# A graph layer with routed experts on one core: the nodes' reciprocal roots computed on VectorE

## What was changed

ScalarE's square root of a node tile's variance and VectorE's reciprocal of it go. VectorE computes `1/sqrt(var + eps)` itself: a half of the sum, a first guess from its bits as an integer, and three Newton steps of two instructions each. The roots of the first norm, on raw rows and batches, stay on ScalarE.

```diff
+ROOT_BITS = float(0x5F3759DF - (1 << 22) - (1 << 31))
...
-        sd = sb("sd", [P, 1])
+        sd = sb("sd", [P, 3])
...
-            def node_root(n):
-                act.wait_ge(s_mv, n + 1)
-                root(sd[:, :], mv[:, 1:2]).then_inc(s_sd, 1)
-
...
                 elif kind == "x2":
-                    node_root(key[0])
                     node_norm(key[0])
...
                 link(dve.bn_stats(st6[:, :], row[:, 0:D]))
-                dve.bn_aggr(mv[:, :], st6[:, :]).then_inc(s_mv, 1)
+                link(dve.bn_aggr(mv[:, :], st6[:, :]))
                 link.mark(dve.tensor_scalar(row[:, X_ID:X_ID + 1], pid, float(n * P), None, ALU.add))
-                dve.wait_ge(s_sd, n + 1)
-                link(dve.reciprocal(row[:, X_RSTD:X_RSTD + 1], sd[:, :]))
+                half, near, step = sd[:, 0:1], sd[:, 1:2], sd[:, 2:3]
+                link(dve.tensor_scalar(half, mv[:, 1:2], EPS, 0.5, ALU.add, ALU.mult))
+                link(dve.tensor_scalar(near.bitcast(I32), half.bitcast(I32), -0.5, ROOT_BITS, ALU.mult, ALU.add))
+                for to in (near, near, row[:, X_RSTD:X_RSTD + 1]):
+                    link(dve.scalar_tensor_tensor(out=step, in0=near, scalar=half, in1=near, op0=ALU.mult,
+                                                  op1=ALU.mult))
+                    link(dve.scalar_tensor_tensor(out=to, in0=step, scalar=-1.5, in1=near, op0=ALU.add,
+                                                  op1=ALU.mult))
                 link(dve.scalar_tensor_tensor(out=row[:, X_NMR:X_NMR + 1], in0=mv[:, 0:1], scalar=-1.0,
                                               in1=row[:, X_RSTD:X_RSTD + 1], op0=ALU.mult, op1=ALU.mult))
                 dve.sem_inc(s_stat, 1)
```

More of the change, by code:

```diff
@@ L393, in gnn_moe_kernel @@
         s_xt = [sem(f"s_xt{u}") for u in range(XBUFS)]
-        s_n1, s_x2, s_mv, s_sd, s_stat, s_h, s_tr, s_hTs, s_log, s_ls, s_exp, s_choice, s_rank, s_route = (
-            sem(q) for q in ("s_n1", "s_x2", "s_mv", "s_sd", "s_stat", "s_h", "s_tr", "s_hTs", "s_log", "s_ls", "s_exp", "s_choice",
+        s_n1, s_x2, s_stat, s_h, s_tr, s_hTs, s_log, s_ls, s_exp, s_choice, s_rank, s_route = (
+            sem(q) for q in ("s_n1", "s_x2", "s_stat", "s_h", "s_tr", "s_hTs", "s_log", "s_ls", "s_exp", "s_choice",
                              "s_rank", "s_route"))
```

## The computation

```python
x = x + _L0_gnn_ref(_layernorm(x), src, dst, edge_weight, W, b)
#   agg = segment_sum(features[src] * edge_weight[:, None], dst);  agg @ W.T + b
x = x + _L0_ffn_ref(_layernorm(x)[None], gate_w, gate_b, w1, b1, w2, b2)[0]
#   probs = softmax(x @ gate_w + gate_b); idx = argmax; pos = rank of the token in its expert
#   y = (relu(x @ w1[idx] + b1[idx]) @ w2[idx] + b2[idx]) * prob * (pos < capacity)
# _layernorm: (x - mean) / sqrt(var + 1e-5)
```

## Where the time went without the edit

| quantity | value |
|---|---|
| time, median of 3 runs | 2482.06 us (2480.7 to 2483.14) |
| profiled execution, own time | 2481.74 us |
| its span | 2479.8 us, mean granted clock 0.851 |
| PE busy | 1830.4 us (74%) |
| POOL (GpSimd) busy | 1789.1 us (72%) |
| DVE (VectorE) busy | 1165.0 us (47%), 5806 instructions |
| ACT (ScalarE) busy | 1096.7 us (44%), 2563 instructions |
| chain that ended last | POOL 60%, issue 22%, PE 7%, DVE 5%, ACT 4% |

### One profiled run, no edit

How to read it: one execution, slowest core, us unless ns; L and a number is a source line. 1 busy time by engine, 2 the same in 40 slices (tenths; PEclk the granted TensorE clock), 3 DMA queues, 4 the chain that set the end, 5 groups by cost and what they waited for, 6 DMA issues and landing times.

```text
span 2479.8 us, 35435 instructions
## 1 busy us (share of the span) xinstructions
PE 1830.4 (74%) x9798; PEld 1189.3 (48%) x9798; DVE 1165.0 (47%) x5806; ACT 1096.7 (44%) x2563; POOL 1789.1 (72%) x1873
## 2 busy tenths in 40 slices
PE   2334466666888898877787778777888887886797
PEld 1112233333555565544554455444555554553697
DVE  7767443334454554444444444444444444443341
ACT  6667523333454554443433444343544454443343
POOL 6677777777777677777777777777777777776661
PEclk9999975556988899887987888888988998897899
DMA  6566433335454564435445454545455455545475
GB/s 226 186 209 200 122 105 114 114 111 190 155 155 130 165 194 120 151 115 190 119 130 173 119 190 126 178 119 167 147 184 157 136 172 191 185 140 170 175 263 212
DMA packets 139884, 397.05 MB, mean 160 GB/s; under 512 B 36197, under 2 KB 62821, under 8 KB 129046
## 3 DMA queue, kind: packets, MB, share of 16 engines
q0 software_dynamic: 89712, 244.29, 33.1%
q1 hardware_dynamic: 46276, 137.66, 15.9%
q10 hardware_dynamic: 3698, 12.80, 1.4%
HBM read 498.88 MB, written 42.89 MB: 218 GB/s over the span
## 4 chain that ended last, share of the span: by engine, by line
POOL 60%; issue 22%; PE 7%; DVE 5%; ACT 4%; DMA 1%; SPq 0%; DVEq 0%; POOLq 0%; ACTq 0%
POOL msg L611 56%; POOL rows_by_expert L639 4%; ACT msg L725 3%; PE ps L970 3%; DVE wsl L1126 3%; PE ps L958 2%; PE ps L869 1%; DVE wsl L1129 1%; DMA rows_by_expert<-xrow,slot_i 1%; ACT wsl L691 0%; DMA hin<-rows_by_expert 0%; ACT pairs L734 0%; SPq L569 0%; DVE aggT L1044 0%; DVE aggT L1040 0%
## 5 line engine op out<-in xcount | busy, mean ns | idle before, releaser
L611 POOL DMA_INDIRECT msg<-normed,src_sb x1462 | 1393.7, 953 | 458.2 <-issue 445.3
L860 PE MATMUL ps<-msg,onehot 128*32 128x256 f32 x3332 | 437.1, 506 | 224.6 <-DMA msg<-normed,src_sb 200.3
L1167 DVE TENSOR_TENSOR aggT<-aggT,ps 128x192 f32 x294 | 104.7, 356 | 883.6 <-PE ps L869 858.6
L970 PE MATMUL ps<-wsl,hmid 128*128 128x256 f32 x1680 | 400.1, 393 | 1.4 <-ACT hmid L781 1.4
L734 ACT COPY pairs<-ps 128x256 f32<-128x256 f32 x294 | 111.4, 379 | 615.9 <-PE ps L860 615.1
L869 PE MATMUL ps<-shift,pairs 128*128 128x96 f32 x1176 | 237.5, 334 | 180.4 <-ACT pairs L734 180.4
L970 PEld LDWEIGHTS ps<-wsl,hmid 128*128 128x128 f32 x1680 | 322.2, 197 | 71.2 <-issue 29.2
L940 PE MATMUL ps<-wsl,hTf 128*128 128x512 f32 x680 | 353.0, 667 | 0.0
L860 PEld LDWEIGHTS ps<-msg,onehot 128*32 128x32 f32 x3332 | 139.9, 128 | 405.4 <-DMA msg<-normed,src_sb 250.7
L869 PEld LDWEIGHTS ps<-shift,pairs 128*128 128x128 f32 x1176 | 191.9, 231 | 247.1 <-ACT pairs L734 243.3
L781 ACT ACTIVATE hmid<-ps,wsl 128x128 f32<-128x128 f32 x840 | 230.6, 381 | 134.9 <-PE ps L958 70.3
(11 more groups left out here) (128 smaller groups left out, 2291.5 us busy)
## 6 DMA issues: line engine op xcount, KB each, us to landing
wsl<-in_wsecond SPq DMA_DIRECT2D x105, 1152.0 KB
wsl<-in_wfirst SPq DMA_DIRECT2D x105, 1028.0 KB
msg<-normed,src_sb POOLq DMA_INDIRECT x1462
xrow<-in_x SPq DMA_DIRECT2D x97, 128.0 KB, 2.4
wsl<-in_x SPq DMA_DIRECT2D x24, 512.0 KB, 4.2
normed<-wsl ACTq DMA_DIRECT2D x24, 512.0 KB, 3.1
hin<-rows_by_expert SPq DMA_DIRECT2D x89, 130.0 KB
msg<-in_x,src_sb POOLq DMA_INDIRECT x204
```

The lines of the kernel that those rows point to most:

```text
L611: pool.indirect_dma_start(out=msg[:, m + j, :], out_offset=None, in_=x if t < RAW else ln_dram, in_offset=bass.IndirectOffsetOnAxis(ap=src ...
L860: last = nc.tensor.matmul(ps[h * QWIN:(h + 1) * QWIN, t % 2, 0:D], onehot[:, j, :], msg[:, j, :], start=i == 0, stop=i == QUARTERS[q][h] - 1)
L970: last = nc.tensor.matmul(ps[:, Y, 0:D], hmid[:, c, :], w2_at(v % 2)[:, c, :], start=c == 0, stop=c == FC - 1)
L1167: dve.tensor_tensor(columns, columns, ps[:, t % 2, D:D + KD * TWIN].rearrange("p (k c) -> p k c", k=KD), ALU.add).then_inc(s_added, 1)
```

## A guess before measuring

The prediction took GpSimd's queue to bound the node step, and the last nodes' chain and TensorE's expert layers to set the end. Its terms were summed as 2482 less about 2.5 us, giving 2479.5 us, range 2472 to 2485.

## On the chip

Slower: a run takes 0.92% more time than it did.

The changed kernel takes 2502.03 us (median of 4, 2500.49 to 2504.63) against 2481.38 us (median of 4, 2474.03 to 2483.14): ratio 1.0092, 95% interval 1.0076 to 1.0108 (the two medians alone give 1.0083, inside the interval). By the medians it is 20.65 us slower. Its traced execution took 2501.27 us, span 2499.3 us.

The account below looks back on a forecast made before the run.

Parts of the forecast that it names:

- GpSimd's queue bounds the kernel around the change: Node step: GpSimd's queue bounds, not ScalarE or VectorE; 1462 gathers of 953 ns, one every 1.25 us.
- ScalarE and VectorE are under half busy, so nothing of it shows under the gathers: Node steps under the gathers: the changed ScalarE and VectorE time was claimed not to show, both engines being under half busy.
- About 245 us of table loads go: ScalarE: 97 loads of 1.28 us at the root and nearly all 97 at the exponential go, about 245 us.
- The Newton steps replace 150 us of waiting: VectorE: about 130 us of added instructions stand in place of about 150 us of waiting for the root.
- One small instruction every 0.19 us: VectorE's chain per node: one dependent small instruction every 0.19 us, so eight take 1.5 us.
- 1.2 us or more are gained at the end: Last nodes, after the gathers: the scatter that waited for the routing comes about 1.2 us earlier.
- up to 1 us: Last two nodes: their exponentials may give back up to 1 us more.
- 0 to 4 us: Gather waits of 11.6 us: may shrink by 0 to 4 us, as pair copies no longer stand behind table loads.
- The strongest way to slower: TensorE's clock low, the gathers' waits doubled, 2492 us: Aggregate's additions and one-hot matrices held back at low TensorE clock; gather waits twice 11.6 us, about 2492 us; slower: 0.08.

## Looking back

### Why the prediction was wrong

It said 2479.5 us, in a range of 2472 to 2485 us, and gave slower a chance of 0.08; the change costs 20.65 us.

The main cause: the reciprocal root stands on a way that TensorE waits for, and the change made that way 1.26 us longer per node. From the end of the variance to the start of ScalarE's normalisation it took 0.81 us before and 2.07 us after, in the rounds at 795 and 791 us. From about 640 to 900 us the kernel catches up, with a node for every two thirds of a tile of edges and an expert's first layer in each round, and TensorE has no slack (busy for 228 of these 260 us before): ScalarE's copies of the layer stand in its queue behind the normalisation, and from 640 to 920 us TensorE waited 45.1 us for them in 13 rounds, against 28.9 us. The gathers, which set the pace of the whole kernel, waited 34.7 us for TensorE against 11.6 us, and the last gather started 22.3 us later. The waits for the copies are 16.2 us of it; some of the rest may be TensorE's granted clock, 0.85 against 0.88 in 640 to 860 us, which no run separates. Keeping ScalarE's root for nodes 0 to 35 alone brought the time back to 2479.27 us, against 2479.34 us for the kernel before beside it.

- *GpSimd's queue bounds the kernel around the change.* Right for most of the run (one gather in 1.25 us where nothing else is queued, one in 1.35 us over the 1970 us with scatters and stores). The exception was in the row that it read: 11.6 us of gather waits between 500 and 1000 us said that somewhere TensorE was already the slower one, and all of them lie between 750 and 900 us. Another 1.3 us of wait, before 340 us, it left out.
- *ScalarE and VectorE are under half busy, so nothing of it shows under the gathers.* This is the step that failed. The busy share over the run (47% and 44%) says nothing of one chain inside a round, so the longer way was put at nothing. The trace of the kernel before had the answer: in 640 to 920 us TensorE waited 28.9 us in 13 times for copies that stand behind the normalisation, 2.2 us a round, and all that is added ahead of the normalisation adds to that.
- *About 245 us of table loads go.* 192 went (ScalarE has 290 instructions fewer, 98 of them roots, and 285.2 us less busy time), and were worth nothing in the stretch that counts: ScalarE loaded the table while it would have waited for the variance. In 640 to 900 us VectorE waited only 5.4 us in 14 nodes for the root, 0.39 us each.
- *The Newton steps replace 150 us of waiting.* That total is a mean of 1.54 us over 98 nodes, and most of it fell where nobody waits for the node: 79.1 us in 21 nodes between 285 and 640 us. The price of the old way must be taken from the rounds that bound, 0.81 us, and not from the mean.
- *One small instruction every 0.19 us.* Nearly: the instruction with two column operands and a third as scalar starts the next 0.25 us later, the others 0.18 to 0.20 us later, so the eight take 1.71 us from 791.03 to the start of the last statistic at 792.74, not 1.5 us.
- *1.2 us or more are gained at the end.* Seen: from the last gather to the end 220.4 against 223.2 us. But the kernel before with only the layer's copies put ahead of ScalarE's normalisation has 220.0 us there with its table loads in place, so the change is not shown to be the reason. The terms of the sum, 1.2 us, up to 1 us and 0 to 4 us, come to 3.7 us at their middles and not to the 2.5 us that was taken off.
- *The strongest way to slower: TensorE's clock low, the gathers' waits doubled, 2492 us.* The sign of this rival was right: the waits tripled. The place was not. The granted clock was 0.50 (1.2 GHz) from 400 to 600 us, and no gather waited there; they waited in 640 to 920 us at a mean grant of 0.87 (0.90 before). And additions and one-hot matrices were not what was held back: the same eight instructions placed behind the release of the statistics left those waits at 12.3 us. That kernel was 5.9 us slower than the kernel before; 2.7 us of it lie behind the last gather, and the rest stays open.

Putting ScalarE's copies ahead of the normalisation gained 14.3 us and left the changed kernel 15.5 us behind the kernel before with the same order. The second way then showed: VectorE's routing of the node before (which row goes to which expert's queue), which TensorE also waits for, stands behind the Newton steps in VectorE's queue (36.0 us of wait against 27.6 us). With the routing moved up as well the changed kernel took 2469.55 us, 13.5 us less than the kernel before beside it, with every Newton step in place; but 9.1 us are what the first of the two orders gives the kernel before too. Two Newton steps more than the change has, on the original order, cost about 53 us.

The Trainium skill, "ScalarE: Activation LUTs", section "What ACT_TABLE_LOAD costs", gives 1283 ns for a load and about 1380 ns more for a drain, 2.66 us for each switch. The trace agrees on the load (1283 ns mean of 97) and shows no drain beside it. In the kernel before an expert's activation ended at 2278.75 us, the load ran from 2278.77 to 2280.05 us and the exponential began at 2280.07 us:

```profile
2278.34 0.41 ACT L781 ACTIVATE hmid<-ps,wsl 128x128 f32<-128x128 f32 x1
2278.77 1.28 ACT L752 ACT_TABLE_LOAD   x1
2280.07 0.21 ACT L752 ACTIVATE rt<-rt 128x8 f32<-128x8 f32 x1
```

By these figures of the Trainium skill the 192 loads that went would come to about 511 us, an estimate; at 1283 ns each they are 246 us. What a load costs the kernel is read from its round: nothing in the round at 794 us, where it ended at 794.59 us and its operand came at 795.15 us.

### What to carry to other kernels

Before moving work between engines, find the stretch in which the pacing engine waits for anything at all, even for 0.5% of the run, and price old and new there, from the operand's arrival to the consumer's start, not by means over the run and not by busy shares. A table load that runs while its engine would wait for data anyway cost nothing here, and taking it out gained nothing; a chain of small dependent instructions is not free if anything that the bounding engine needs stands behind it in the same queue or behind its consumer in another. When such a wait is opened, look for the next one before judging: here two ways ended at the same engine, and only with both opened did the gathers of the changed kernel run through that stretch without waits. And a change that moves no time in a stretch may still have eaten its slack: three steps took TensorE's wait for rows after 920 us from 114.3 to 36.1 us while no gather waited there, and with two more the gathers waited 56.7 us there and the kernel took about 53 us more.

### What was not expected of the hardware

A table load and the next function follow each other without a gap (0.02 us). TensorE's mean granted clock between 285 and 640 us was 0.60 in the traced execution with the change, and 0.97 and 0.96 in those of the kernel with both orders moved and of the one with five steps. It differs between executions of one kernel on one chip: the 31 of the kernel before have a mean grant over the whole run of 0.85 to 0.86 or of 0.90 to 0.91, and times from 2472.84 to 2483.97 us at the first and from 2476.09 to 2483.22 us at the second. The gathers waited the same 1.3 us between 285 and 640 us at 0.60 and at 0.96, so the loss does not hang on that stretch; with five steps they waited 46.6 us in 640 to 920 us, at a mean grant of 0.85.
